# The blocks that row products read are loaded ahead of the 54-row blocks, from pair 3 on

## The edit

For pairs 3 to 7 the twelve loads of a pair are put in another order: first all eight heavy ones (Q and K, side 0 and then side 1) and then the four light ones. Before, K's heavy and light blocks of both sides went first and then Q's. The heavy loads of these pairs now count on a semaphore of their own, for which the pair's first row product on each side waits; the wait for the light blocks is placed in `turn_max` of that pair. Bytes, number of loads, the queue and the wait that releases a slot stay as they were.

```diff
+        later_heavy = [sem(f"later_heavy{i}") for i in range(SLOTS)]
...
+        LATER_HEAVIES, LATER_LIGHTS = 2 * 2 * 2, 2 * 2
...
+        def load_later(eng, p):
+
+            for load, landed in ((load_heavy, later_heavy), (load_light, slot_landed)):
+                for side in range(2):
+                    for q in (True, False):
+                        load(eng, p, q, side, landed[p % SLOTS])
...
             for p in range(PAIRS - SLOTS):
                 sp.wait_ge(exp_done, 32 * (p + 1))
-                load_rows(sp, p + SLOTS, False)
-                load_rows(sp, p + SLOTS, True)
+                load_later(sp, p + SLOTS)
...
+                if p >= SLOTS:
+                    lights_landed(p)
                 pe.wait_ge(max_ready, n + 1)
...
-                before = 0 if p % SLOTS else SIDE_LOADS - FIRST_LIGHTS
-                if p < SLOTS:
-                    pe.wait_ge(first_landed[p], SIDE_LOADS * DMA)
-                pe.wait_ge(slot_landed[p % SLOTS], ((2 * (p // SLOTS) + 1) * SIDE_LOADS - before) * DMA)
+                if p >= SLOTS:
+                    pe.wait_ge(later_heavy[p % SLOTS], p // SLOTS * LATER_HEAVIES * DMA)
+                    return
+                pe.wait_ge(first_landed[p], SIDE_LOADS * DMA)
+                pe.wait_ge(slot_landed[p], SIDE_LOADS * DMA)
+
+            def lights_landed(p):
+
+                first = SIDE_LOADS if p % SLOTS else FIRST_LIGHTS
+                pe.wait_ge(slot_landed[p % SLOTS], (first + p // SLOTS * LATER_LIGHTS) * DMA)
```

## The program it belongs to

```python
qc = q - q.mean(axis=-1, keepdims=True)
kc = k - k.mean(axis=-1, keepdims=True)
scores = einsum('bhsd,bhtd->bhst', qc, kc) / D + q_var[..., :, None] * k_var[..., None, :] / D
attn = softmax(scores)
x = layernorm(x + (attn @ v) @ Wo)
h = silu(tlin(x, w1)) * tlin(x, w2)
h = gelu(tlin(h, h1)); h = gelu(tlin(h, h2))
out = layernorm(x + tlin(h, w3))
```

## The kernel as it stood

| what | before |
|---|---|
| median of 3 runs | 339.95 us (339.68 to 351.15) |
| the profiled execution | 342.05 us, span of its slowest core (core 3) 340.3 us |
| spans of all cores | 331.1 to 340.3 us |
| PE, ACT, DVE busy on core 3 | 315.4, 235.0, 230.0 us |
| PE's row products (L1029) waiting for DMA into Q, core 3 | 5.0 us in 3 waits, longest 2.6 |
| the same on core 1; on core 4 | 2.6 us in 2 waits; none |
| ACT idle before the exponentials behind those waits, core 3 | 2.77 us (at 100.58), 3.92 (at 125.09), 1.00 (at 169.02) |
| ACT idle at the same place of a pair that did not wait, core 3 | 0.28 us (at 189.89) |

### Profiler output for the unedited kernel

The page is one execution under the profiler, slowest core; times in us unless marked ns, Lnnn a source line. Parts: engine busy times, 40 slices in busy tenths (PEclk is TensorE's granted clock), DMA queues, the critical chain, the costliest instruction groups (busy, mean ns, idle before and its releaser), DMA issues.

```text
span 340.3 us, 5280 instructions; the slowest of 8 cores (331.1 to 340.3 us)
## 1 busy us (share of the span) xinstructions
PE 315.4 (93%) x1943; PEld 154.0 (45%) x1943; DVE 230.0 (68%) x422; ACT 235.0 (69%) x473; POOL 51.8 (15%) x87
## 2 busy tenths in 40 slices
PE   5999997899979969999999999999679999999994
PEld 3345553333322313323223232222568888888884
DVE  4686467799979957999999999992527521112125
ACT  1488576688869948999899899998526632342253
POOL 9809511111111111021111120000000000000000
PEclk9999999799999978999999999999979999999998
DMA  7655586876836846847667545000000000000001
GB/s 185 194 187 169 137 268 208 221 243 176 238 106 196 232 139 188 231 135 216 170 201 243 171 131 183 0 0 2 2 4 0 1 2 0 1 0 2 0 0 62
DMA packets 17970, 41.19 MB, mean 121 GB/s; under 512 B 2966, under 2 KB 9198, under 8 KB 17942
## 3 DMA queue, kind: packets, MB, share of 16 engines
q0 software_dynamic: 7040, 23.80, 23.7%
q1 hardware_dynamic: 10902, 17.01, 16.8%
HBM read 24.32 MB, written 4.95 MB: 86 GB/s over the span
## 4 chain that ended last, share of the span: by engine, by line
PE 65%; ACT 12%; DMA 9%; SPq 7%; issue 3%; DVE 3%; ACTq 0%; DVEq 0%
PE ps_row L1209 21%; PE ps_sum L1083 10%; PE ps_col L1060 9%; DMA Q<-q_rows 8%; ACT probs L639 7%; PE ps_col L929 6%; PE ps_row L1029 5%; PE ps_col L955 3%; SPq L389 3%; SPq L394 2%; SPq L388 2%; DMA x_in<-in_x_keys 2%; PE ps_col L1209 2%; ACT above L612 1%; ACT Q L589 1%
## 5 line engine op out<-in xcount | busy, mean ns | idle before, releaser
L757 DVE TENSOR_REDUCE part_max<-ps_row 128x1 f32<-128x512 f32 x216 | 135.4, 683 | 12.3 <-PE ps_row L1029 10.4
L639 ACT ACTIVATE probs<-ps_col 128x512 f32<-128x512 f32 x192 | 102.2, 627 | 19.6 <-PE ps_col L1060 18.4
L1029 PE MATMUL ps_row<-K,Q 54*128 54x512 bf16 x216 | 71.7, 392 | 7.3 <-DMA Q<-q_rows 5.0
L1060 PE MATMUL ps_col<-Q,K 54*128 54x512 bf16 x324 | 74.5, 393 | 0.2 <-DVE part_max L751 0.2
L1083 PE MATMUL ps_sum<-probs,V 128*17 128x512 f32 x512 | 68.2, 605 | 0.7 <-ACT probs L639 0.6
L1209 PE MATMUL ps_row<-hid,weights 128*128 128x512 f32 x256 | 59.7, 395 | 0.0
L1209 PEld LDWEIGHTS ps_row<-hid,weights 128*128 128x128 f32 x256 | 48.2, 188 | 11.3
L1060 PEld LDWEIGHTS ps_col<-Q,K 54*128 54x128 bf16 x324 | 26.2, 94 | 58.2 <-ACT probs L639 39.5
L888 DVE TENSOR_TENSOR hid<-raw,hid 128x512 fp32r<-128x512 f32 x24 | 16.5, 689 | 48.3 <-ACT hid L703 48.2
L1060 PE MATMUL ps_row<-Q,K 54*128 54x512 bf16 x108 | 42.3, 391 | 0.0
L639 ACT ACTIVATE probs<-ps_row 128x512 f32<-128x512 f32 x64 | 41.4, 646 | 0.0
(11 more groups left out here) (124 smaller groups left out, 348.2 us busy)
## 6 DMA issues: line engine op xcount, KB each, us to landing
weights<-w_stage POOLq DMA_DIRECT2D x22, 512.0 KB, 5.8
w_stage<-in_ffn_h POOLq DMA_DIRECT2D x16, 512.0 KB, 4.7
K<-k_rows SPq DMA_DIRECT2D x16, 216.0 KB
k_rows<-stage SPq DMA_DIRECT2D x8, 384.0 KB, 6.2
w_stage<-in_ffn_w POOLq DMA_DIRECT2D x6, 512.0 KB, 5.4
K<-k_rows SPq DMA_DIRECT2D x16, 144.0 KB
x_in<-in_x_keys SPq DMA_DIRECT2D x4, 512.0 KB, 7.9
K<-k_rows SPq DMA_DIRECT2D x16, 72.0 KB
```

Of the source, the lines that this page charges most:

```text
L639: nc.scalar.activation(probs[g % 2][:, e, :], col_bank[COL_BANK[4 * g + e]][:, :], ACT.Exp).then_inc(exp_done, 1)
L757: nc.vector.reduce_max(part_max[:, p, side, tile, c:c + 1], row_bank(RING_AT[("row", n)]), AX_X).then_inc(row_free, 1)
L1029: nc.tensor.matmul(row_bank(RING_AT[("row", n)]), Q[p % SLOTS][side][rows, tile * P:(tile + 1) * P], K[p % SLOTS][side][rows, c * BANK:(c ...
L1060: nc.tensor.matmul(col_bank[COL_BANK[k]][:, :], K[p % SLOTS][side][rows, tt * P:(tt + 1) * P], Q[p % SLOTS][side][rows, :], start=(half == ...
```

## A guess before measuring

It took row-product waits in the attention stage to bound the slowest cores, then core 4, without waits: a floor near 334 us plus 1.75 us of profiled time beyond span gives 335.8; predicted 336.0, range 333.5 to 339.2.

## Timing with the edit

The edit saved 1.1% of the run time.

The changed kernel takes 335.78 us (median of 4 runs), against 339.81 us for the kernel before beside it. The ratio is 0.9889, with a 95% interval of 0.9847 to 0.9931: faster by about 1.1%. Some executions of every kernel here are slower than the rest, many of them with some cores at a lower granted clock; medians are over all executions, while ratios, intervals and times called like-for-like leave the slow ones out.

What follows compares the result with a forecast made beforehand.

Steps and rivals of the forecast that it cites:

- row products waiting for their loads bound the slowest cores: Attention stage: waiting row products hold up PE's fixed order and starve the exponentials; core 3 falls from 340.3 to about 332 us.
- the waits cost core 3 about 8.4 us: Core 3's three waits, attention stage: 6.9 us of idle ACT plus an estimated 1.5 us for the reduced clock.
- the part of the clock: Core 3, attention stage: an estimated 1.5 us lost to the reduced clock, on top of 6.9 us of idle ACT.
- the heavy blocks would land in time: Core 3, pair 4: the last heavy block lands between near 115 and 120.2 us, before it is wanted at 120.9.
- The early end: Core 3, pair 4: with half of the backlog, the last heavy block lands near 115 us.
- The late end: Core 3, pair 4: the last heavy block still needs 7.7 us, as the last load did, and lands at 120.2.
- both parts of the change are needed: Loads and waits of pairs 3 to 7: not stated in the prediction, which gave no size for either part alone.
- the heavy blocks might land no earlier: Rival: weights' transfers keep DMA engines full, so only light blocks move behind, where `turn_max` waits; about 341 us, no separate chance.
- the slowest core would be one that had not waited: Whole kernel: core 4, with no waits, stands at 334.0 us and sets a floor near 334.
- the light blocks are wanted much later: Attention stage, pairs 3 to 7: light blocks are wanted only most of a pair later; no size in us given.

## Looking back

### Why the prediction was right

The forecast was 336.0 us and the measured time 335.78, faster by 1.1% and within the stated range. The main cause is that the row products of pairs 3 to 7 no longer wait for their loads: over all cores these waits summed to 10.5 us in the profiled execution before and to none after. The steps of the forecast:

- **That row products waiting for their loads bound the slowest cores: right, and the main cause.** Before, the row products of core 3 waited 5.0 us in all for Q's last load, and its attention stage, first to last exponential, took 173.4 us. After, no core waits there and core 3's stage takes 165.1. The kernel before with the light blocks of pairs 3 to 7 not loaded at all, so that only the heavy half was waited for, took 336.77 us with a stage of 166.1 to 166.8 us on every core. Removing the waits is the gain, and nothing else about the light loads is worth more.
- **That the waits cost core 3 about 8.4 us, 6.9 of idle ACT and 1.5 of reduced clock: right in the sum and in the idle time; the part of the clock was not measured.** Its stage shrank by 173.4 - 165.1 = 8.3 us, and ACT's idle time ahead of the exponentials fell from 19.6 to 12.8, by 6.8. No run separates the rest. The span fell by 10.2, as this execution also reached its first exponential 2.4 us earlier, at 59.8 instead of 62.2, which the change does not touch. A wait costs more than its length. With 23.8 us of waits forced on core 3 (old order, wait for the heavy half only, loads released two steps later), its stage took 202.5 us, 37.4 more than in the changed kernel. PE came back slow there: behind one wait the granted clock stood at 0.50. The Trainium skill, "TensorE: Matmul & The Clock Gate", section "Part 1: The HAM clock gate", has it that activity releases the throttle; the trace agrees, 0.50 in the window behind an idle one and 1.00 where PE stayed busy.
- **That the heavy blocks would land in time, between 115 and 120.2 us with 120.9 wanted, which is 9.2 to 14.4 us after the first issue against 15.1: right in its outcome, and both ends were off.** In the changed kernel the heavy blocks of a pair are complete 11.8 us after the first issue on average, 9.6 to 13.9 over 40 sets, and wanted at 14.7. The early end supposed that half of the bytes means half of the time, and no set of the changed kernel was that fast. The late end took over the 7.7 us from the last issue to the landing of the worst pair; the mean was 5.9 us before and is 6.2 after, where the last heavy load is the eighth of twelve. So the blocks land earlier because they are issued earlier, and hardly because less is queued with them. The slack is 2.9 us on average and 0.8 in the tightest case: with the loads released about 5.0 us later the changed kernel took 350.3 us instead of 335.6.
- **That both parts of the change are needed was implied, not argued, and the runs bear it out.** The new order with the old wait for all twelve loads took 345.9 us against 339.3 before, so it is a loss. The separate wait with the old order took 337.91, not measurably different from before (0.9982, 0.9945 to 1.0019): its heavy blocks were complete after 13.9 us on average and after 16.0 in the worst case, so some waits stayed. With both released later it took 369.73 us against 350.3 for the changed kernel. The Trainium skill, "DMA: Bandwidth & Descriptors", section "Queues, rings and completion order", says that on each DMA engine descriptors are consumed in ring order. The trace agrees as far as it goes: in the changed kernel the heavy blocks, which are issued first, are complete after 11.8 us and the whole set after 16.2.
- **That the heavy blocks might land no earlier because the weights' transfers fill the DMA engines, with about 341 us then: did not happen.** They land at 11.8 us where the whole set landed at 14.8. But the weights seem to slow them. In the run with the old order and the loads released later, the four sets issued after the last weights transfer had been issued were complete in 9.0 to 10.2 us and the other 36 in 12.7 to 16.3. No run leaves the weights out, so this is read from one execution and not tested.
- **That the slowest core would be one that had not waited, near 334 us: right in size, wrong in the core, and that it came within 0.3 us is partly luck.** The forecast took core 4, at 334.0, and it moved to 333.3. The slowest core after is core 2, at 333.8; it had waited 0.7 us before and rose by 1.1, as it reached its first exponential 2.1 us later. In the two other like-for-like executions after, the slowest is core 1 at 334.2 and core 6 at 333.4. The floor is thus what the spread of the opening stage leaves, and it kept an improvement of 10 us on one core down to 4 us in the metric.
- **That the light blocks are wanted much later: right.** `turn_max` for pair 4 ran at 138.96 us on core 3, 38 us after the first load of that pair was issued and 20 us after its last one had landed, and no core shows a wait there for the loads.

### What to carry to other kernels

When the first consumer of a set of loads needs only part of it, give that part its own semaphore and issue it first, and do both: here the order alone cost 6.6 us and the semaphore alone gave nothing that could be measured, while together they gave 4. Estimate when that part lands from when its last load is issued, and not from its share of the bytes. Price such a wait on the slowest core by how long its starved engine is idle and by the clock that PE has afterwards, and cap the gain by the cores that hardly wait, over several executions, as the slowest one changes. Then read the slack from the semaphore counts, or delay the loads on purpose once: the waits do not show it, as there are none while slack is left.

### What the runs showed of the hardware that was not expected

- Issuing the heavy blocks first made the complete set land later: 16.2 us after the first issue on average in the changed kernel, against 14.8 before, and still 15.6 with the short loads of Q at the end and the old wait for all twelve loads. The last issue ended 8.8 to 9.0 us after the first in all three. The cause was not found.
- A load's time from issue to landing hardly depended on how many loads were still to be issued behind it: 6.2 us on average for the last heavy load as the eighth of twelve (4.1 to 8.3 over 40 sets) and 5.9 for the twelfth in the kernel before (4.2 to 8.2). With the light blocks not loaded at all it was 5.2.
- A wait of the row products cost 1.5 to 1.6 times its length. Summed over the eight cores, the attention stage was longer than in the changed kernel by 17.2 us for 10.5 us of waits (before), 56.9 for 38.0 (new order, waiting for all twelve loads), 78.1 for 48.1 (changed kernel, loads released later) and 256.2 for 156.3 (old order, heavy half waited for, released later). The clock behind a wait is one part of the extra; how much of it was not separated.
